# Cross-attention with a quantised feed-forward: the turn-out of keys and queries placed two items behind their projection, with two buffers for the keys' parts

### What is the reference?

```python
q = (x @ Wq + bq).reshape(1, B * N, H, hd)
kv = (cond @ Wkv + bkv).reshape(1, -1, 2, H, hd)
k, v = (kv[:, :, 0], kv[:, :, 1])
q = _fq_sym(transpose(q * scale), axis=-1)     # int8 steps for each token and head
k = _fq_sym(transpose(k), axis=-1)             # int8 steps for each context row and head
v = _fq_sym(transpose(v), axis=2)              # int8 steps for each column, over all rows
attn = softmax(q @ k^T)                        # then quantised to 8 bits, times v, projection, feed-forward
```

### What does the change do?

TensorE turns out item i-2 behind the projection of item i in place of item i-1, and ScalarE copies out item i-2 in place of item i-1. The keys' three parts lie in two buffers, chosen by the tile's parity, and ScalarE's write of the high part waits for the turn-out of tile t-2 in place of t-1. Room for the second buffer is made by moving small tiles into free words of the arena and by letting keys and queries share one byte tile (`q8 = k8`), for which VectorE waits for ScalarE's last read of the query bytes. Behind the loop two items are turned out in place of one.

```diff
+    TURN_LAG = 2
-        parts = ph.sb("parts", [P, 3, C], BF16)
-        amax, kscale, inv = (ph.sb(n, [P, H]) for n in ("amax", "kscale", "inv"))
+        parts = ph.sb("parts", [P, 2, 3, C], BF16)
+        amax, kscale, inv = (view(H) for i in range(3))
...
-        q8 = ph.sb("q8", [P, C], I8)
+        q8 = k8
...
@@ gpsimd: differences
-                nc.gpsimd.tensor_tensor(rest1[0:r, :], kq[0:r, :], parts[0:r, 0, :], ALU.subtract).then_inc(rest_ready, 1)
+                nc.gpsimd.tensor_tensor(rest1[0:r, :], kq[0:r, :], parts[0:r, t % 2, 0, :],
+                                        ALU.subtract).then_inc(rest_ready, 1)
...
@@ tensor: the loop
                 project(i)
-                if i >= 1:
-                    turn_out(i - 1)
+                if i >= TURN_LAG:
+                    turn_out(i - TURN_LAG)
...
-            turn_out(N - 1)
+            for i in range(N - TURN_LAG, N):
+                turn_out(i)
@@ scalar: parts_of
                 act.wait_ge(kq_ready, t + 1)
-                if t:
-                    act.wait_ge(kT_ready, item_of["k", t - 1] + 1)
-                nc.scalar.activation(parts[0:r, 0, :], kq[0:r, :], ACT.Copy).then_inc(hi_ready, 1)
+                if t >= 2:
+                    act.wait_ge(kT_ready, item_of["k", t - 2] + 1)
+                nc.scalar.activation(parts[0:r, t % 2, 0, :], kq[0:r, :], ACT.Copy).then_inc(hi_ready, 1)
@@ scalar: the loop
-                if i >= 1:
-                    copy_out(i - 1)
+                if i >= TURN_LAG:
+                    copy_out(i - TURN_LAG)
...
-            copy_out(N - 1)
+            for i in range(N - TURN_LAG, N):
+                copy_out(i)
@@ vector: split
                 steps.then_wait(nc.vector.reciprocal(inv[0:r, :], kscale[0:r, :]))
+                after_first(dve, qi_ready, sum(kind == "q" for kind, _ in ITEMS[:i]))
                 steps.then_wait(nc.vector.tensor_tensor(heads(k8[0:r, :]), heads(kf[0:r, :]),
                                                         over(inv[0:r, :], HD), ALU.mult))
```

More of the change, by code:

```diff
@@ L167, in prepare @@
         v_scale = ph.sb("v_scale", [P, C])
-        parts = ph.sb("parts", [P, 3, C], BF16)
-        amax, kscale, inv = (ph.sb(n, [P, H]) for n in ("amax", "kscale", "inv"))
+        parts = ph.sb("parts", [P, 2, 3, C], BF16)
+        amax, kscale, inv = (view(H) for i in range(3))
         wT = ph.sb("wT", [P, PIECE], BF16)
[L171 to L175, removed]
+        power, inverse, floor = (view(B) for i in range(3))
+        exponent = view(B, I32)
+        stats = view(8)[:, 0:6]
+        mv = view(4 * HALF_Q).rearrange("p (i t s) -> p i t s", i=2, s=2)
+        var_eps, root, rec, rstd = (view(2 * HALF_Q).rearrange("p (i t) -> p i t", i=2) for i in range(4))
         qiT = ph.sb("qiT", [P, Q_TILES, CC, P], BF16)
         qi = ph.sb("qi", [P, 2, C], BF16)
-        q8 = ph.sb("q8", [P, C], I8)
-        tiny, per_127, root_hd = (ph.sb(n, [P, H]) for n in ("tiny", "per_127", "root_hd"))
+        q8 = k8
+        tiny, per_127, root_hd = (view(H) for i in range(3))
+        assert at[0] <= KT * C
         qf = kf
@@ L375, in differences @@
                 after_first(pool, lo_ready, t)
-                nc.gpsimd.tensor_tensor(rest1[0:r, :], kq[0:r, :], parts[0:r, 0, :], ALU.subtract).then_inc(rest_ready, 1)
+                nc.gpsimd.tensor_tensor(rest1[0:r, :], kq[0:r, :], parts[0:r, t % 2, 0, :],
+                                        ALU.subtract).then_inc(rest_ready, 1)
                 pool.wait_ge(mid_ready, t + 1)
                 pool.wait_ge(rest_ready, t + 1)
-                nc.gpsimd.tensor_tensor(parts[0:r, 2, :], rest1[0:r, :], parts[0:r, 1, :],
+                nc.gpsimd.tensor_tensor(parts[0:r, t % 2, 2, :], rest1[0:r, :], parts[0:r, t % 2, 1, :],
                                         ALU.subtract).then_inc(lo_ready, 1)
@@ L436, in turn_out @@
                     last = nc.tensor.transpose(ps_t[:, n // 8, n % 8, 0:r],
-                                               parts[0:r, n // CC, (n % CC) * P:(n % CC + 1) * P], ident[0:r, 0:r])
+                                               parts[0:r, t % 2, n // CC, (n % CC) * P:(n % CC + 1) * P], ident[0:r, 0:r])
                 last.then_inc(kT_ready, 1)
@@ L490, in parts_of @@
                 act.wait_ge(rest_ready, t + 1)
-                nc.scalar.activation(parts[0:r, 1, :], rest1[0:r, :], ACT.Copy).then_inc(mid_ready, 1)
+                nc.scalar.activation(parts[0:r, t % 2, 1, :], rest1[0:r, :], ACT.Copy).then_inc(mid_ready, 1)
             def integers_of(t):
```

### Where does the old version spend its time?

How to read it: one execution, slowest core, us unless ns; L and a number is a source line. 1 busy time by engine, 2 the same in 40 slices (tenths; PEclk the granted TensorE clock), 3 DMA queues, 4 the chain that set the end, 5 groups by cost and what they waited for, 6 DMA issues and landing times. The chain is left out here.

```text
span 2674.4 us, 53048 instructions
## 1 busy us (share of the span) xinstructions
PE 2214.1 (83%) x20036; PEld 1184.3 (44%) x20036; DVE 2475.5 (93%) x3614; ACT 2010.5 (75%) x1862; POOL 1427.8 (53%) x1863
## 2 busy tenths in 40 slices
PE   8899999788887887778887788877877888878886
PEld 4454455334444444444444444444444444444443
DVE  6998757699999999999999999999999999958997
ACT  4455444378888888888888888888888888865654
POOL 2432223145667676676766667676676766540001
PEclk9999999967778888887878877788778777779999
DMA  7566554599999999999999999999999999990000
GB/s 229 144 158 139 109 119 106 131 193 178 198 184 200 208 175 208 198 191 190 204 203 176 207 202 188 190 198 202 182 202 196 187 201 174 188 216 30 16 21 24
DMA packets 1406581, 445.80 MB, mean 167 GB/s; under 512 B 1337444, under 2 KB 1377892, under 8 KB 1405224
## 3 DMA queue, kind: packets, MB, share of 16 engines
q1 hardware_dynamic: 1391288, 402.62, 80.6%
q10 hardware_dynamic: 15120, 41.05, 5.7%
HBM read 80.70 MB, written 44.12 MB: 47 GB/s over the span
## 5 line engine op out<-in xcount | busy, mean ns | idle before, releaser
L914 DVE TENSOR_SCALAR_CACHE_REDUCE arena<-a_ps_s 128x1281 f32<-128x1281 f32 (+1 forms) x1280 | 1823.7, 1487 | 14.3 <-PE a_ps_s L854 7.7
L961 ACT ACTIVATE arena<-arena,a_bias,a_row_scale 128x3328 uint8<-128x3328 f32 (+1 forms) x512 | 1560.5, 3049 | 231.3 <-POOL a_bias L1026 231.1
L854 PE MATMUL a_ps_s<-arena,q_rep 96*128 96x512 bf16 (+2 forms) x3840 | 1201.8, 434 | 346.2 <-DVE arena L914 317.0
L854 PEld LDWEIGHTS a_ps_s<-arena,q_rep 96*128 (+1 forms) x3840 | 310.3, 108 | 780.1 <-DVE arena L914 451.4
L867 PEld LDWEIGHTS a_ps_o<-v_head,a_nT 128*128 128x128 f16 x13056 | 525.9, 102 | 255.1 <-issue 140.8
L867 PE MATMUL a_ps_o<-v_head,a_nT 128*128 128x32 f16 x13056 | 514.6, 182 | 19.5 <-POOL a_nT L1034 18.2
L1033 POOL CAST a_nT<-arena 128x1664 int16<-128x1664 uint8 x256 | 402.2, 1571 | 201.9 <-DMA arena<-arena 200.3
L1034 POOL CAST a_nT<-arena 128x1664 int16<-128x1664 uint8 x256 | 403.6, 1577 | 0.0
L1022 POOL TENSOR_SCALAR a_row_max<-a_row_max,a_part_max 128x1 f32<-128x1 f32 x256 | 92.5, 361 | 347.3 <-DVE arena L914 340.6
L376 POOL TENSOR_TENSOR p_rest<-p_kq,p_parts 128x512 f32<-128x512 f32 (+1 forms) x51 | 75.2, 1475 | 287.7 <-ACT p_parts L486 287.7
L406 PE MATMUL p_ps_k<-p_wkv,p_ctxT 128*128 128x512 f32 (+1 forms) x408 | 186.1, 599 | 0.0
(11 more groups left out here) (151 smaller groups left out, 1923.0 us busy)
## 6 DMA issues: line engine op xcount, KB each, us to landing
k_parts_transposed<-arena SPq DMA_DIRECT2D x25, 768.0 KB, 6.6
values<-arena SPq DMA_DIRECT2D x51, 256.0 KB, 6.6
p_ctx<-in_ctx_dram SPq DMA_DIRECT2D x25, 512.0 KB, 5.0
arena<-k_parts_transposed ACTq DMA_DIRECT2D x42, 240.1 KB, 4.3
arena<-in_L_ffn_W_dram SPq DMA_DIRECT2D x8, 1024.0 KB, 8.0
arena<-k_parts_transposed ACTq DMA_DIRECT2D x42, 160.1 KB, 3.6
a_late_v<-values ACTq DMA_DIRECT2D x21, 288.0 KB, 4.3
a_late_v<-values ACTq DMA_DIRECT2D x21, 256.0 KB, 4.3
```

Of the source, the lines that this page charges most:

```text
L854: last = nc.tensor.matmul(ps_s[:, b, n0:n0 + w], q, k_parts[0:3 * HD, slot, start[c] + n0:start[c] + n0 + w], start=True, stop=True)
L914: nc.vector.tensor_scalar(s_row[:, u, start[c]:start[c] + size[c]], ps_s[:, (u + c) % 2, 0:size[c]], 1.0, None, ALU.mult, ALU.max, accum_o ...
L961: nc.scalar.activation(out, s_row[:, u, keys_of_half[half]], ACT.Exp, scale=row_scale[:, u, 0:1], bias=bias[:, u:u + 1], accum_out=zsum[:, ...
```

### How fast was the old version?

| | |
|---|---|
| median of 3 runs | 2672.44 us (2672.35 to 2679.45) |
| span of the profiled execution, on this core | 2674.4 us |
| TensorE, VectorE, ScalarE, GpSimd busy | 2214.1, 2475.5, 2010.5, 1427.8 us |
| first 530 us: TensorE, VectorE, ScalarE, GpSimd busy | 491.0, 410.2, 244.7, 160.1 us |
| granted TensorE clock, 0 to 510 us | 0.97 in one 50 us window (100 to 150), 1.00 in all others |

### Faster or slower?

New time over old: 1.0041, so close to no change.

The changed kernel takes 2688.59 us in the median of 7 runs (2682.05 to 2691.74), the kernel before 2674.27 us beside it (2672.35 to 2680.68). The ratio is 1.0041, with a 95% interval of 1.0024 to 1.0057: slower by about 11 us, between 6.4 and 15.2 us; the two medians themselves lie 14.3 us apart, within that. The prediction's 2674 us and its range up to 2682 us miss it. The profiled execution has a span of 2687.9 us, against 2674.4 us.

What follows compares the result with a forecast made beforehand. The prediction took TensorE to bound the first stage; minus 4 us of waits plus 6 us in the tail and behind the loop made about 2 us longer, 2674 us, between 2664 and 2682.

Steps and rivals of the forecast that it cites:

- the tail: Behind the last key tile: the values' load goes 5 us later, at 494.07 us, putting nearly 5 us onto the path.
- What bounds the stage: First stage: TensorE bounds it, busy for 491 of the first 530 us.
- the wait for GpSimd's low part: First stage, before the turn-out of keys: TensorE's 11.9 us wait for GpSimd, the only wait the change takes away.
- the prediction's own argument on ScalarE: First stage: TensorE still waits, behind item i's projection, until ScalarE finishes round i-1; copy-out and high-part write don't move in time.
- The gain of 3 to 5 us: First stage: six waits like the one in the stretch shown, plus a few hidden ones, give back 3 to 5 us.
- 0.8 of 1.44 us of TensorE's wait for ScalarE: Stretch shown: GpSimd ends at 304.77, ScalarE at 304.16 us; 0.6 of 1.44 us idle goes, the rest stays.
- the 4 us in the sum: First stage: the gain from shorter TensorE waits, entered in the sum as minus 4 us.
- the second turn-out behind the loop: Behind the loop: the extra turn-out and copy (0.4 and 0.6 us) add about 1 us.
- a way to a slower kernel, at 2683 us: Start of attention: late load shifts first heads' loads too, twice the loss, nothing won before; slower by over 0.3%: chance 0.13.

### Why was the prediction wrong?

**The main cause: a load that stands behind a key store in SyncE's queue.** The stage was 7.75 us ahead at key tile 40 and 0.41 us behind at key tile 42. In between VectorE waited 11.0 us for the second half of x, 2.5 us before the change. The load was issued at 394.85 us (394.67 before), because the key store in front of it waits for a copy-out that the change puts one item later. TensorE stood idle for 6.65 us by it and then ran at a granted clock of 0.74, which cost another 1.6 us: together the 8.2 us of the loss. With that load alone issued ahead of the store (at 372.76 us) VectorE's wait was gone, attention began 9.1 us earlier, and the ratio to the kernel before fell from 1.0041 to 0.9999. The rest of the outcome is the same kind of loss in the tail, 5.2 us for the load of the values, which the prediction had.

**What bounds the stage: right up to key tile 40.** The prediction said that TensorE does. Its waits from 60 to 400 us shrank from 16.9 to 9.9 us, and the lead grew by 7 us. From key tile 40 on, what decided were VectorE's waits for two loads, that of x and that of the values. That the change would take away the wait for GpSimd's low part held by name (11.9 us before, none after), but 7.0 us of it, from 60 to 200 us, came back as waits for ScalarE (6.0 us) and for the weights' turn-out (1.1 us), as the prediction's own argument on ScalarE has it.

**The gain of 3 to 5 us: mis-sized, 7.75 us.** The step that failed was that neither ScalarE's copy-out nor the point at which it may write the high part moves in time. That holds in a run of keys alone, where the old and the new order release the write behind the same projection; there the gain was below 1 us in 23 tiles. Where queries stand between keys it doesn't: 7.0 us were won between key tiles 23 and 40. The earlier write of the high part is the smaller share. With two buffers but the turn-out one item behind, ScalarE's 30.4 us of waits for a turn-out from 205 to 400 us were gone, and only 1.5 us were won. The other 5.5 us came with the later turn-out itself. In the one stretch that was read closely, behind the projection of query 4, the prediction kept 0.8 of 1.44 us of TensorE's wait for ScalarE; measured was no wait, since ScalarE now copies out a query in 0.59 us where it had a key tile in two steps that took 1.5 us together. How the 5.5 us divide between this shorter copy and the low part's wait isn't shown.

**No term for x: the step that turned the sum.** The prediction put this loss, 8.2 us, at nothing without a reason. It followed the queue only behind the last key tile, where the later copy-out delays the values' load, and left out that the same queue holds the load of x at key tile 38 behind a key store. The clue was in the trace before, where VectorE already waited 2.5 us for x. That wait cost nothing (with the loads of x and of the values moved ahead in the kernel before, key tile 42 kept its place), so it looked harmless; but it meant that the load already came late, and that a lead won upstream would be lost at it. The two misses on the way to key tile 42 have opposite signs (3.75 us more gain than the 4 us in the sum, 8.2 us of loss that it lacked), so the total lies closer to the forecast than the steps do.

**The tail: right in mechanism and nearly in size.** Predicted were nearly 5 us for the load of the values, which stands behind the last key and value stores, and about 1 us for the second turn-out behind the loop. VectorE's wait grew from 2.73 to 7.90 us (+5.2), and between the last query's projection and attention 1.4 us were added. With the values' load moved ahead of the last key stores as well, another 8.2 us went and the kernel was 0.42% faster than before.

The sum in the trace: -7.75 up to key tile 40, +8.16 up to key tile 42, +0.52 up to query 10, +5.18 for the values, +0.86 up to query 15 and +1.37 at the end are +8.34, by which the starts of attention differ. The 0.86 us go with the clock: behind the wait for the values TensorE was idle for 6.75 us (3.27 us before), and the round behind it (a turn-out, a turn-in and a product) took 6.66 us at a granted clock of 0.61, where it had taken 5.81 us at 0.71. The prediction also had a way to a slower kernel, at 2683 us, by which the first heads' loads would cost time within attention. The start of attention shows nothing of it: its first product starts 1.75 us behind the issue of the last query load in both kernels. Of the measured 11 us (6.4 to 15.2) some 3 us lie behind the first stage and aren't located. From the start of attention to the end of the profiled execution the kernel before took 2141.0 us and the changed one 2146.1 us, but the same part, with the same program, took 2140.3 us with the turn-out put back and 2146.7 us with the load of x moved, so differences of that size don't follow the length of the first stage. What is shown as cause is the 8.3 us.

The Trainium skill, TensorE: Matmul & The Clock Gate, in the section "Architectural detail: the array is 16× 32×32, not 1× 128×128", calls the queues of ScalarE and VectorE strictly first in, first out. The trace agrees: TensorE had begun the keys' product of tile 41 at 393.14 us (it takes 3.6 us), and VectorE took it up only at 406.50 us, behind the moments of x at 404.61 us that had waited for the load.

The Trainium skill, DMA: Bandwidth & Descriptors, in the section "Two DMAs through the same engine are not ordered", wants the issuing engine to wait for the first transfer's semaphore before it issues one that depends on it. This kernel does so for the values, and the trace shows the order: in the changed kernel the issue of the last value stores ended at 499.16 us, the load was issued 2.8 us later, at 502.00 us, and its data were used at 508.80 us.

### What carries over to other kernels?

Where one engine issues stores and loads in a fixed order, each load inherits the waits of every store in front of it. Before a producer's output is moved one step later, list what stands behind its store in that queue and compare the time at which each is needed; a wait for a load that is off the path (2.5 us here) marks a load that already comes late. A lead won in one stretch is worth only what the next fixed time (here a load issued at 394.85 us) lets through, so move such loads first, or with the change.

### What was not expected of the hardware?

- GpSimd's gap ahead of its reduction over partitions, which no semaphore explains in the profile, was 5.6 us in the kernels before and after, 7.0 us with both loads moved in the changed kernel and 9.8 us with both moved in the kernel before. In the last it came onto VectorE's path (3.4 us).
- After TensorE's 6.65 us of idle time at 408 to 415 us its granted clock was 0.74 in the next 6 us (between 2.4 GHz for 1.00 and the lower level of 1.2 GHz), and from the turn-out to the start of the second product of the next item it took 6.17 us (414.80 to 420.97) in place of 4.55 us in the round before (400.01 to 404.56): the wait cost 1.6 us beyond itself.
- The kernel before had a median of 2674.27 us in one set of runs and 2681.29 us in another, 7.0 us apart, against an effect of 11 us. Only ratios to runs of the same set, and single places in the traces, told the kernels apart.
